# Issuing two of the four loads of x from ScalarE's queue instead of SyncE's

## What was changed

Chunks 1 and 3 of x are issued from ScalarE's instruction stream, ahead of its other work, and chunks 0 and 2 from SyncE's. Destinations, sizes and semaphores are the same.

```diff
         @block.sync
         def _(sp):
-            for c in range(CHUNKS):
+            for c in range(0, CHUNKS, 2):
                 sp.dma_start(res[:, c * CT:(c + 1) * CT, :], x[c]).then_inc(x_in[c], 16)
             at = EXP * EXP
             sp.dma_start(w_qk[:, :, :], wqk).then_inc(w_qk_in, 16)
...
+            for c in range(1, CHUNKS, 2):
+                act.dma_start(res[:, c * CT:(c + 1) * CT, :], x[c]).then_inc(x_in[c], 16)
             act.wait_ge(small_set, 2)
             act.activation(small[:, 1:2], small[:, 0:1], ACT.Sqrt)
             root(0)
```

## The computation

```python
xn = layernorm(x)
Q, K, V = xn @ Wq.T, xn @ Wk.T, xn @ Wv.T          # 32 heads, 8 key/value heads, D = 8
Q, K = rope(Q), rope(K)
attn = softmax(Q @ K.T / sqrt(D)) @ V @ Wo.T        # per head
shared = (silu(xn @ shared_gate) * (xn @ shared_up)) @ shared_down
routed = sum over the top 2 of 8 experts of p_e * ((silu(xn @ w_gate[e]) * (xn @ w_up[e])) @ w_down[e])
out = x + attn + shared + routed
```

## Baseline

| what | us |
|---|---|
| median of 3 runs | 129.12 (129.03 to 129.22) |
| the profiled execution's own time | 129.19 |
| span of its slowest core (core 3) in the profile | 127.2 |
| spans of the 8 cores | 126.6 to 127.2 |
| PE busy in the span | 119.6 (94%) |
| DVE busy | 103.8 (82%) |
| ACT busy | 94.2 (74%) |
| POOL busy | 69.0 (54%) |

### Profiler output for the unedited kernel

One profiled execution on the slowest core, in us unless ns is written; L12 is line 12 of the kernel. 1 busy time (PEld: TensorE's weight loads), 2 busy tenths in 40 slices (PEclk: granted clock), 3 DMA queues, 4 the chain that ended last, 5 costly groups with the idle time before them and its releaser, 6 DMA issues.

```text
span 127.2 us, 2989 instructions; the slowest of 8 cores (126.6 to 127.2 us)
## 1 busy us (share of the span) xinstructions
PE 119.6 (94%) x1144; PEld 60.1 (47%) x1144; DVE 103.8 (82%) x154; ACT 94.2 (74%) x184; POOL 69.0 (54%) x109
## 2 busy tenths in 40 slices
PE   5979999799989999999999999999999999999990
PEld 1348687377666554233323232424333233348990
DVE  6598897899997999999899899889889952447262
ACT  4038876845467767999999999999899999990000
POOL 7501468894699499699697194089949120000000
PEclk9999999999999999999999999999999999999999
DMA  4999999650078970010010001012010010012002
GB/s 105 185 326 292 307 327 375 197 90 8 5 330 212 244 278 16 0 41 5 0 41 0 5 1 41 5 41 82 3 46 0 0 41 5 26 44 80 20 1 82
DMA packets 9597, 12.42 MB, mean 98 GB/s; under 512 B 1120, under 2 KB 6896, under 8 KB 9328
## 3 DMA queue, kind: packets, MB, share of 16 engines
q1 hardware_dynamic: 9584, 12.24, 31.6%
HBM read 9.35 MB, written 2.89 MB: 96 GB/s over the span
## 4 chain that ended last, share of the span: by engine, by line
PE 63%; DVE 22%; DMA 5%; ACT 4%; issue 2%; ACTq 1%; SPq 1%; DVEq 0%
PE psum L954 23%; PE psum L927 14%; DVE unit_max L729 12%; PE psum L901 10%; PE psum L977 6%; PE psum L939 5%; DMA res<-x 5%; ACT probs L582 2%; PE psum L911 2%; DVE rope_a L662 1%; PE psum L914 1%; DVE rope_b L676 1%; PE psum L961 1%; DVE rope_a L657 1%; ACTq L124 1%
## 5 line engine op out<-in xcount | busy, mean ns | idle before, releaser
L729 DVE TENSOR_REDUCE unit_max<-psum 128x2 f32<-128x1024 f32 (+1 forms) x74 | 75.2, 1072 | 4.6 <-PE psum L901 4.1
L582 ACT ACTIVATE probs<-psum 128x512 f32<-128x512 f32 (+1 forms) x119 | 65.5, 641 | 2.3 <-PE psum L927 2.1
L954 PE MATMUL psum<-probs,v_aug 128*32 128x256 f32 x512 | 37.2, 388 | 0.1
L901 PE MATMUL psum<-k_stack,q_stack 51*128 51x512 bf16 x128 | 25.2, 381 | 0.6 <-ACT gu L549 0.6
L927 PE MATMUL psum<-q_stack,k_stack 51*128 51x512 bf16 x128 | 24.6, 384 | 0.5 <-DVE unit_max L729 0.4
L954 PEld LDWEIGHTS psum<-probs,v_aug 128*32 128x32 f32 x512 | 11.9, 108 | 17.2 <-ACT probs L582 6.5
L927 PEld LDWEIGHTS psum<-q_stack,k_stack 51*128 51x128 bf16 x128 | 6.4, 93 | 19.3 <-ACT probs L582 8.5
L424 POOL CAST neg_parts<-neg_max 128x8 bf16<-128x8 f32 x8 | 1.8, 219 | 20.1 <-DVE neg_max L736 20.1
L901 PEld LDWEIGHTS psum<-k_stack,q_stack 51*128 51x128 bf16 x128 | 7.8, 93 | 9.9 <-issue 3.4
L548 ACT ACTIVATE gate<-psum 128x256 f32<-128x256 f32 x10 | 3.8, 384 | 8.9 <-PE psum L939 8.1
L939 PE MATMUL psum<-x_high,w_gu_high 128*128 128x256 f32 x32 | 9.7, 304 | 0.7 <-ACT gu L549 0.6
(11 more groups left out here) (107 smaller groups left out, 148.4 us busy)
## 6 DMA issues: line engine op xcount, KB each, us to landing
gu<-wgu SPq DMA_DIRECT2D x10, 256.0 KB, 9.0
w_dn<-wdn SPq DMA_DIRECT2D x1, 1280.0 KB, 7.7
res<-x SPq DMA_DIRECT2D x4, 256.0 KB, 4.2
xn<-weights_by_expert SPq DMA_DIRECT2D x1, 1024.0 KB, 5.1
heads_out<-heads SPq DMA_DIRECT2D x8, 128.0 KB, 1.9
q_stack<-q_stacks SPq DMA_DIRECT2D x6, 96.0 KB, 3.9
k_stack<-k_stacks SPq DMA_DIRECT2D x12, 48.0 KB, 3.3
spread_all<-spread SPq DMA_DIRECT2D x1, 384.5 KB, 9.0
```

The lines of the kernel that those rows point to most:

```text
L582: act.activation(probs[:, i % PSLOTS, part * BLK:(part + n) * BLK], psum[:, bank:bank + n, :].rearrange("p b n -> p (b n)"), ACT.Exp, scal ...
L729: nc.vector.tensor_reduce(unit_max[:, g % 2, a * OT + qt, part:part + n, kh], psum[:, bank:bank + n, :], AX.X, ALU.max).then_inc(max_done, 1)
L901: last = nc.tensor.matmul(pb((PLACE["max", m] + e) % RING), q_stack[rows, p, t, a, qt * P:(qt + 1) * P], k_stack[rows, p, kh * BLK:(kh + 1 ...
L954: last = nc.tensor.matmul(pb(COLLECT)[h * VW:(h + 1) * VW, 0:OWN], v_aug[:, v // 2 * 2 + e, kt, :], probs[:, i % PSLOTS, h * OWN:(h + 1) * ...
```

## A guess before measuring

The prediction took VectorE's run through layer norm and rotation as the bound: 129.12 us + 0.4 (later first load) - 0.1 (fourth load's former pace) = 129.4 us, range 128.7 to 129.9.

## Measured

The edit cost 3.3% of the run time.

The changed kernel takes 133.32 us (median of 4 runs, 133.06 to 133.67) against 129.09 us for the kernel before in the same comparison (129.03 to 129.22): ratio 1.0329, 95% interval 1.0306 to 1.0352. It is slower by about 4.2 us, where 0.3 us was forecast.

A forecast was written before the change was run, and what follows sets the result against it.

The forecast's parts named there:

- What bounds the kernel there: Layer norm and rotation: VectorE's run, almost gapless from the last load of x to the first score maxima, sets the pace.
- the fourth load's earlier landing: Fourth load of x, landing at 8.16 us before: landing earlier pays nothing on the slowest core.
- the 0.1 us that the prediction took off: VectorE's run: about 0.1 us less delay passed on, where the fourth load set the pace before.
- ScalarE's table load is free: ScalarE's start: the 1.28 us table load moves behind the two issues, ending near 3 us, before the square root at 5.12.
- How late the first load becomes: Head of VectorE's run: the second load's 256 KB, 0.84 us at 311 GB/s, moves simultaneously and delays the first by 0.4 us.
- The prediction's way to a faster kernel: Start of loads: two queues start the stream sooner, first load no later, fourth's wait gone; 128.8 us, chance of faster 0.27.
- What the lateness costs: VectorE's run: the first load's 0.4 us delay enters at its head and passes on, less about 0.1 us.
- the saved issue time: SyncE's stream: two of four issues, 1.80 us together, removed; third load and all weights issued up to 0.9 us earlier.

## Review

### Why the prediction was wrong

**The cause, first.** The change made the first chunk of x land at up to 6.5 us instead of 3.4 to 4.2 us on about half of the cores, and the 4.2 us follow from that. The chunk shares the 16 DMA engines with a chunk that ScalarE's queue brings at the same moment; on most of the late cores some engines are then not done with it when the transfers come to a near standstill around 5 us, in which engines hold single packets of 2 KB for over 1 us. On the slowest core four of the 16 finished it 1.1 to 1.3 us after the twelfth. About 2.3 us are the delay, and 1.6 to 1.9 us are TensorE's half clock, which follows from waiting for it.

**What bounds the kernel there: right for the kernel before, not for the one after.** The prediction said that VectorE's run from the first statistics to the first maxima sets the pace and that a delay at its head passes on. It passed on: the first statistics moved by 2.45 us between the slowest cores. But the first maxima moved by 4.52 us and the span by 4.3 us, as TensorE, at half clock, set the pace of the slowest core between them.

**That the fourth load's earlier landing pays next to nothing: right.** After the change the six later statistics run without a wait on every core. On the slowest core they took 2.23 us before and 2.05 after, near the 0.1 us that the prediction took off. The two cores that used to wait 0.54 and 0.24 us for it weren't the slowest.

**That ScalarE's table load is free: right.** It ended at 2.99 us, and the square root wants it after 7 us.

**How late the first load becomes: this step failed.** The sum allowed 0.4 us, and the first statistics moved by 2.45 us. The prediction took 256 KB at 311 GB/s, 0.84 us if fully interleaved, and "a little under half of it, 0.4 us". That is the price of one more chunk ahead in the same queue: with all loads from SyncE and the second chunk ahead of the first, the statistics started at 4.3 to 4.6 us on all cores and the time rose by 0.36 us. Two queues at once are another matter. With only the fourth chunk moved to ScalarE, the same 256 KB in competition, four cores still started at 4.2 to 4.4 us and four at 6.3 to 6.5 us, and the kernel took 132.25 us. The mean rate hid two things. A load is whole when the slowest of its 16 shares is, and with two queues those shares spread on half of the cores. And the transfers pause near 5 us. That pause stood in the rates of before (0 GB/s in seven slices of 0.125 us, from about 4.6 to 5.5 us, on the slowest core), just behind the landing of the first chunk. The right estimate would have asked what happens if the landing slips past it. The prediction's way to a faster kernel, that two queues start the stream sooner, didn't come true either: the first data packet began at 1.8 to 2.4 us, against 1.8 to 2.0 before.

**What the lateness costs: a term was missing.** The prediction let the delay pass on one to one and said nothing of TensorE's clock. TensorE's warm-up of 14 matmuls ended shortly before the first tile came (0.91 us of idle time on the slowest core). On the slowest core after, with 3.04 us of idle time, the granted clock fell to its lower level, 1.2 GHz, until about 15.7 us, and the projection of Q took 3.36 us instead of 1.99. Lengthening the warm-up from 14 to 20 matmuls in the changed kernel, with the load just as late, brought the clock back to 1.0 on all cores and the time from 133.32 to 131.71 us. Idle time alone doesn't decide it: core 2 idled 2.99 us and kept full clock.

**The maximum over eight cores.** A delay that strikes half of the cores, changing from run to run, delayed all four runs (133.06 to 133.67 us). Four cores of the profiled execution lost nothing (126.8 to 127.0 us).

**The rival causes.** That a second queue always makes the first load late is ruled out: with every chunk cut in halves, one from each queue, both queues were at work from 0.79 us on and in the profiled run the first chunk was on time on all cores (statistics from 3.8 to 4.4 us), with the clock at full speed; that run's 131.05 us come with later chunks up to 2.1 us late. (In two other runs of it one core had a mean clock of 0.987, unexplained.) That a late first chunk needs ScalarE's stream to do its harm is ruled out too: with the first chunk third in SyncE's queue, and nothing issued by ScalarE, the kernel took 134.24 us, with the same late statistics and the same half clock.

The Trainium skill, page "DMA: Bandwidth & Descriptors", section "Issuing engines are not separate DMA queues", states that transfers started by the scalar and sync engines run on the same 16 DMA engines and interleave, so that issuing from two saves only issue time. The traces agree: the second load's completion packets follow the first's by about 0.09 us, one by one, and the saved issue time, 0.9 us of SyncE's stream, bought nothing. The same page, section "Queues, rings and completion order", says that each DMA engine takes turns between the queues it has work for. That fits loads issued at the same moment. It doesn't fit the kernel in which ScalarE's loads were issued only once the first chunk had landed, at 3.79 us: their first packets moved at 8.5 us, after 1.5 MB of SyncE's loads. There the measurement decides; whether the loads waited in the DMA engines or ahead of them isn't shown.

Still open: why the transfers pause near 5 us in kernels that differ only in the order of loads, and why the shares of two simultaneous loads spread on some cores and not on others, in changing places. The late cores are those whose transfers began slowly (190 to 282 KB begun by 3.25 us, against 354 to 418 KB), but what slowed them isn't shown.

### What to carry to other kernels

When one load starts the critical chain, keep everything else out of its way: a second queue that starts at the same moment competes with it, and its landing is that of the slowest of 16 shares, not the mean rate. Before moving loads, look in the transfer rates for a pause and ask whether a landing on the near side of it can slip to the far side. And ask what a late first tile does to TensorE's clock: a warm-up that just fits one arrival time can turn a late load into a slow TensorE as well.

### What the runs showed of the hardware

- A load issued later from another engine's queue isn't served in turn with what the first queue already holds. ScalarE's loads issued at 3.79 us began to move at 8.5 us, after 1.5 MB of SyncE's loads, and the second chunk was there at 11.3 to 13.5 us; that kernel took 138.07 us.
- Loads issued at the same moment from two queues alternate, their completion packets following one another by about 0.09 us.
- The transfers nearly stop around 5 us on most cores, before the change too: on its slowest core no packet began for 0.9 us, while 16 packets of 2 KB were under way for 1.2 to 2.5 us each (median packet 0.084 us).
- The granted clock isn't a matter of the idle time alone: in the changed kernel cores 0 and 2 idled 2.56 and 2.99 us before their first tile and kept full clock, core 6 idled 2.10 us and fell to half.
